# Moving activation loads of a fused attention and FFN layer to other DMA queues

### Which function is being tuned?

```python
x = x + attn(layernorm(x))       # q, k, v projections, RMS norm, rotary, causal
                                 # softmax with a tanh cap, y @ Wo.T + bo
x = x + ffn(layernorm(x))
# ffn: router picks 2 of 8 experts; each adds a rank-8 LoRA to dense weights
gate = x @ W_gate + lora(x) + expert_lora(x, w)
up = x @ W_up + lora(x) + expert_lora(x, w)
hidden = silu(gate) * up
out = hidden @ W_down + lora(hidden) + expert_lora(hidden, w)
```

### What was edited?

Six loads name another engine for their issue. Buffers, sizes, waits and the places in the program's text stay as they are; stores stay on SyncE.

```diff
@@ a1: x tiles of the whole sequence @@
-                    ld = dma("sync", buf[:], xf[g * 128:(g + 1) * 128, :],
+                    ld = dma("sync" if g % 2 == 0 else "gpsimd",
+                             buf[:], xf[g * 128:(g + 1) * 128, :],
                              f"x{g % 2}", deps=cur.get(f"xfree{g % 2}", []))
@@ a1b: the core's own x tiles @@
-                    ld = dma("sync", buf[:], xo[j * 128:(j + 1) * 128, :],
+                    ld = dma("sync" if j % 2 == 0 else "gpsimd",
+                             buf[:], xo[j * 128:(j + 1) * 128, :],
                              f"x{j % 2}", deps=cur.get(f"xfree{j % 2}", []))
@@ b2: attention output, then x for the residual @@
-                ldy = dma("sync", buf[:].rearrange("p (jj t) -> p jj t", jj=CC),
+                ldy = dma("scalar", buf[:].rearrange("p (jj t) -> p jj t", jj=CC),
                           yt[:, tb * TBW:(tb + 1) * TBW].rearrange(
                               "(jj p) t -> p jj t", p=128),
                           f"ytl{tb % 2}", deps=[ytw] + ytl_free[tb % 2])
...
-                    ldx = dma("sync", xob[tt % 2][:],
+                    ldx = dma("gpsimd", xob[tt % 2][:],
                               xo[tt * 128:(tt + 1) * 128, :],
                               f"xo{tt % 2}", deps=xo_free[tt % 2])
@@ f1: x1 tiles @@
-                        ld = dma("sync", buf[:], out[trow:trow + 128, :],
+                        ld = dma("sync" if tt % 2 == 0 else "scalar",
+                                 buf[:], out[trow:trow + 128, :],
                                  f"x1l{tt % 2}", deps=x1w + x1_free2[tt % 2])
@@ f2: x1 tiles for the residual @@
-                            ld = dma("sync", x1l2[q % 2][:],
+                            ld = dma("scalar", x1l2[q % 2][:],
                                      out[trow:trow + 128, :],
                                      f"x1f{q % 2}",
                                      deps=[(DS("x1st0"), DS("x1st0").n),
```

### What does the profiler show before the change?

The page is one execution under the profiler, slowest core; times in us unless marked ns, Lnnn a source line. Parts: engine busy times, 40 slices in busy tenths (PEclk is TensorE's granted clock), DMA queues, the critical chain, the costliest instruction groups (busy, mean ns, idle before and its releaser), DMA issues. The chain is left out here.

```text
span 6022.4 us, 53413 instructions; the slowest of 8 cores (5958.2 to 6022.4 us)
## 1 busy us (share of the span) xinstructions
PE 3956.7 (66%) x17625; PEld 1754.5 (29%) x17948; DVE 1700.2 (28%) x3447; ACT 1582.6 (26%) x3304; POOL 295.6 (5%) x167
## 2 busy tenths in 40 slices
PE   2444433666566666563565179999867189998866
PEld 1222211222222222221233134444323144444322
DVE  2444445522523623521222320001111410001111
ACT  1111122486486586585000110000000210000000
POOL 0000000000000000000000001111111001111110
PEclk8777765899899899897787579999878589999987
DMA  4111113100100000003322537777998357777998
GB/s 89 49 42 42 49 56 91 20 6 3 21 6 3 7 6 3 8 6 65 93 70 93 111 42 71 75 72 80 104 135 95 105 49 70 70 74 83 104 137 113
DMA packets 798013, 364.10 MB, mean 60 GB/s; under 512 B 755608, under 2 KB 778904, under 8 KB 781088
## 3 DMA queue, kind: packets, MB, share of 16 engines
q0 software_dynamic: 729328, 204.90, 33.8%
q1 hardware_dynamic: 68416, 155.76, 7.9%
HBM read 523.32 MB, written 41.94 MB: 94 GB/s over the span
## 5 line engine op out<-in xcount | busy, mean ns | idle before, releaser
L1059 PE MATMUL pb<-ln2f,wgub 128*128 128x512 bf16 x2752 | 1045.5, 380 | 8.1 <-DVE rauf L882 1.8
L1046 PE MATMUL pb<-ln2f,wgub 128*128 128x512 bf16 x2636 | 1001.4, 380 | 0.0
L668 PE MATMUL pb<-esbT,vt 128*128 128x512 bf16 x1048 | 419.1, 400 | 476.4 <-ACT esbT L659 458.8
L1167 PE MATMUL pb<-hb,wdb 128*128 128x512 bf16 x2690 | 678.9, 414 | 44.6 <-DMA wdb<-wd 39.4
L634 ACT ACTIVATE tsbT<-pb 128x512 f32<-128x512 f32 x1088 | 582.0, 586 | 127.8 <-PE pb L623 116.5
L659 ACT ACTIVATE esbT<-tsbT 128x1024 bf16<-128x1024 f32 x544 | 574.6, 1056 | 128.9 <-DVE tsbT L646 83.0
L677 PE MATMUL pb<-esbT,onesm 128*128 128x512 bf16 x1088 | 438.7, 403 | 23.8 <-ACT esbT L659 20.8
L1088 DVE TENSOR_TENSOR hb<-sg,pb 128x512 bf16<-128x512 f32 x172 | 118.3, 688 | 1152.9 <-ACT sg L1083 1152.9
L1167 PEld LDWEIGHTS pb<-hb,wdb 128*128 128x128 bf16 x2752 | 285.5, 105 | 415.2 <-issue 151.1
L1083 ACT ACTIVATE sg<-pb 128x512 f32<-128x512 f32 x172 | 102.7, 597 | 1144.2 <-PE pb L1069 1123.2
L1046 PEld LDWEIGHTS pb<-ln2f,wgub 128*128 128x128 bf16 x2752 | 269.0, 98 | 329.2 <-issue 4.9
(11 more groups left out here) (162 smaller groups left out, 3611.0 us busy)
## 6 DMA issues: line engine op xcount, KB each, us to landing
wgub<-wgu POOLq DMA_DIRECT2D x86, 1024.0 KB, 10.1
wdb<-wd POOLq DMA_DIRECT2D x64, 1376.0 KB, 14.2
xb<-xf SPq DMA_DIRECT2D x32, 1024.0 KB, 4.8
x1l<-out SPq DMA_DIRECT2D x32, 1024.0 KB, 6.9
xb<-xo SPq DMA_DIRECT2D x16, 1024.0 KB, 4.8
xob<-xo SPq DMA_DIRECT2D x16, 1024.0 KB, 6.9
out<-x1s SPq DMA_DIRECT2D x16, 1024.0 KB, 4.8
out<-x1l SPq DMA_DIRECT2D x16, 1024.0 KB, 4.8
```

Of the source, the lines that this page charges most:

```text
L668: first=(kc == 0), last=(kc == nk - 1): e.matmul(pb[2][:, 0:512], vt[:, kc * KV + g * 128:kc * KV + (g + 1) * 128], esbT[:, off:off + 512] ...
L1046: e.matmul(pb[0 + sp][:, 0:NSP], wb_[:, (0 * CC + cc) * 128: (0 * CC + cc + 1) * 128], ln2f[:].rearrange("p (cc t) -> p cc t", cc=CC) [:, ...
L1059: e.matmul(pb[2 + sp][:, 0:NSP], wb_[:, (1 * CC + cc) * 128: (1 * CC + cc + 1) * 128], ln2f[:].rearrange("p (cc t) -> p cc t", cc=CC) [:, ...
L1167: e.matmul(pb[0 + (cb % 2)][:, 0:NSP], wb_[:, fc * 128:(fc + 1) * 128], hb[:, fc * BT + half * NSP: fc * BT + (half + 1) * NSP], start=fir ...
```

### How fast was the old version?

| what | us |
|---|---|
| two timed runs | 6003.89 and 6313.48 (median 6158.68) |
| the profiled execution | 6024.2 |
| its span, slowest core | 6022.4 |
| TensorE busy | 3956.7 (66% of the span) |
| VectorE busy | 1700.2 (28%) |
| ScalarE busy | 1582.6 (26%) |
| GpSimd busy | 295.6 (5%) |

### What did the forecast say?

The prediction saw the gain where loads stand in line behind stores, mainly in the output projection. 125 + 58 - 32 - 5 = 146 us off the profiled 6024 gave near 5880 us, range 5805 to 5970.

### Faster or slower?

New time over old: 0.9744, so faster.

The changed kernel takes 0.9744 of the time before (95% interval 0.9717 to 0.9771): about 2.6% faster. Its profiled execution took 5878.6 us, with a span of 5877.1 us, against 6024.2 and 6022.4.

What follows compares the result with a forecast made beforehand.

Steps and rivals of the forecast that it cites:

- The output projection: Output projection: yt and x loads on other queues are fetched ahead into the second buffer, taking some 125 of 134 us off.
- The residual loads of the FFN's down part (f2): Second FFN half: second load comes early, third waits for the first store; 17 us per inner boundary, 12 per end, 58 us.
- The first FFN part (f1): First FFN half: odd x1 loads stand in ScalarE's stream behind the previous tile's sigmoid; cost 4 us for each of eight tiles, 32 us.
- GpSimd's slower issue: Attention layernorms: odd loads go to GpSimd with a buffer of lead; 5 us charged for slower issue there.

### Why the forecast came out, and which of its terms did not

The forecast was 5880 us from a profiled 6024, a ratio of 0.976; measured was 0.9744. The main cause is the one it named: in the output projection (b2) the loads of the attention output yt and of the residual x were issued by SyncE behind stores that still waited for their data, and issued elsewhere they come ahead into the second buffer. The stage fell from 521.1 to 397.9 us in the mean of the cores, 123.2 of the 147.4 us that the span lost. With these two moves alone it fell to 392.5 us. With all loads left on SyncE, only written ahead of the stores, it fell to 393.0 us and the kernel to 0.9766 (0.9728 to 0.9805) of the time before: the order in line is the cause, and other queues are one way to change it.

1. *The output projection: of 134 us of waits, three for yt and twelve for x, 125 go.* Right. The waits for x fell from 92.6 to 4.8 us per core and the three later waits for yt (37.2 us) vanished. The forecast took off some 9 us because the early second yt load shares the DMA with that of the weight Wo. The first wait, for yt and Wo, did grow from 70.0 to 74.1 us, but with the two moves alone it was 70.2, so that no cost of sharing is shown; 4.8 us of waits for x remain.

2. *The residual loads of the FFN's down part (f2): the second of four comes early, the third still waits for the first store; 17 us less at each of two inner boundaries and 12 at each of two ends, 58 us.* The mechanism held, the term was too large: f2 took 31.1 us less. One part is the size of an inner boundary. TensorE's stand there was read as 33.6 us on one core; the mean was 29.0 and fell to 17.5, 11.5 us each. At the ends TensorE's idle time fell by 13.7 each, and the four boundaries by 49.6 from the first add on. The larger part is a step that the forecast lacked: what a boundary gives back. The waits for the weight W_down rose from 22.4 to 41.1 us, and 49.6 - 18.7 is 30.9. With most of each W_down load left out in both versions those waits were zero and the same move saved 53.9 us. In the first block of f2 the DMA ran at a share of 0.97 before; that a longer stand lets the weight loads catch up fits this, but no row shows it by itself. With this move alone only 8.1 us came back; why, stays open.

3. *The first FFN part (f1): the odd x1 tiles, now loaded from ScalarE's stream, cost 4 us each for eight tiles, 32 us.* This step failed. ScalarE did wait 35.8 us per core for its own late loads, 4.5 for each tile, but the layernorm part of f1 grew by 4.5 us in all, and by 2.4 with the layernorm moves alone. The forecast charged the wait itself, after it had named 5.3 us of slack ahead of the square root, against which a landing time of 6.9 us leaves 1.6 to pay; and 6.9 is the median of the loads of f1 and f2 together, while those of f1 landed in 5.1. The square root waits for VectorE's statistics, and VectorE was still busy with the router of the tile before. It had to wait for an odd tile in the second tile of each block alone, 5.4 us per core.

4. *5 us for GpSimd's slower issue of the odd layernorm loads of the attention part.* Not seen: the odd tiles landed 5.0 us after issue by GpSimd against 4.8 by SyncE, with a buffer of lead, and the two layernorm stages of attention took 784.2 + 160.8 us against 783.6 + 160.2.

That the total is as close as it is, is luck: two errors cancelled, 27 us too much gain in f2 and 27.5 us too much cost in f1. What was not luck is the output projection, whose term was forecast to within 2 us.

More issuing engines by themselves brought nothing: the stage took 393.0 us with all its activation loads on SyncE and 392.5 with three issuers. This agrees with the Trainium skill's page "DMA: Bandwidth & Descriptors", section "Issuing engines are not separate DMA queues": DMAs started by different engines run on the same 16 DMA engines.

### What carries over to other kernels?

A second buffer hides little if the load that fills it stands in one engine's stream behind a store that waits for compute; here VectorE still waited some 7.7 us for each of twelve x tiles. Look for loads and stores of one loop that alternate on one queue, and write the load ahead of the store, or give it to an engine that is idle in that stage. Charge a moved load only with what reaches past the slack of its consumer, and read that slack where the chain goes on, from the engine that the next instruction waits for (here VectorE), not from the engine that waits for the load. In a stage with a DMA share near 1, allow for part of a stall that you remove to come back as a wait for the next transfer: here 8 to 19 us of 49. And read a stand from all cores: one core gave 33.6 us where the mean was 29.0.

### What was not expected of the hardware?

- Single transfers took longer without cost: on the profiled cores x tiles of the output projection landed 9.4 us after issue in the median (6.9 before), the stores of x1 7.3 (4.8 before), and the stage was 123 us shorter. With everything on SyncE, loads ahead of stores, it was 7.4 and 5.5 us; what lengthens them was not separated.
- A longer stall can be partly free: in the down part of the FFN, at a DMA share of 0.97 to 0.99, 49.6 us of boundary were removed and 18.7 us came back as waits for W_down, whose loads, on the profiled cores, landed in 15.7 us in the median against 14.2.
